# First layer two chunks deep, its input loaded first, the second layer's weights halved beside it, and the norms' powers chunk by chunk

## The chip, the cores and the metric

One core of a Trainium2 chip runs the kernel. The metric is the device time of a run in microseconds (us). The engines are PE (TensorE, matmuls and transposes), ACT (ScalarE), DVE (VectorE), POOL (GpSimd) and SP (SyncE, which here only starts transfers); each works through its own list of instructions in order, and semaphores hold one back until another has done its part. SBUF is the core's working memory, PSUM the small one that PE writes.

## The reference

Four layers act on 16 x 256 tokens of 128 numbers, one after the other. In each, `xn = layernorm(x)` and `x = x + attention(xn) + ffn(xn)`. Layer 0 is the simple one, and the one that the change rebuilds:

```python
xn = _layernorm(x)                       # mean and variance of each token's 128 numbers
q = exp(-square(xn @ Wq + bq) / 2);  k = exp(-square(xn @ Wk + bk) / 2);  v = xn @ Wv + bv
coeff = sum(q * k, over the 8 numbers of a head)
x = x + (coeff * v) @ Wo + bo + xn @ ternary(weight).T * alpha + bias
```

Layer 1 has softmax attention with 16 heads of 64 behind a second norm, and 8 experts of which each token uses two (`w1`, `w3`, `w2`). Layers 2 and 3 have causal attention with 16 heads of 8 and again 8 experts. Layers 1 and 2 norm twice (a layer norm, then an RMS norm or the experts' own layer norm), so their two factors for each token come out of two powers of -1/2.

## The kernel before, in words

The 4096 tokens lie in SBUF as `x`, 32 tiles of 128 tokens; a chunk is four tiles (512 tokens), and there are eight chunks (`NCH`). Every engine has its own function, and each function walks through the stages in the same order: setup, the statistics of the input (N0), layer 0 (L0), and then for each further layer the router's norm and logits (R), the routing (T), attention (A), experts (M) and the addition of their results (C).

**Start.** SP issues, in this order, chunk 0 of `x`, 38 transfers of constants and small vectors (counted by `const_in`), eight transfers of layer 0's weights (`att_in[0]`), chunks 1 to 7 of `x`, the experts' weights of layer 1 (`load2`, `xd_flat`, `flat1`), its attention weights (`region`), and then twelve writes of blank rows to DRAM. DVE's setup waits for the constants and for ACT's sum of the ternary weights; after it DVE waits for all of `x`, takes the statistics of the eight chunks (`measure`, L1799: `bn_stats`, `bn_aggr` and a copy into `mv`), and POOL then makes the norm's factor `rstd` for all 32 tiles in one go (`norms`, L727: L739 adds epsilon, L740 is the power).

**Layer 0** (PE L1570, ACT L859, DVE L2247) is a hardware loop over the eight chunks, and its steps hang on one another within the chunk: DVE normalises four tiles into `xn` (L1816), PE turns them (L1205), ACT copies the result to `xnT` (L852), PE projects q, k, v and the ternary product (into `sco[0]`, `sco[1]`, `pt`, `acc`), ACT squares q and k (L864) and adds v's bias (L867), DVE adds the two squares (L2250), ACT takes the exponential (L870), PE sums over the heads (`ob`, L1577), DVE multiplies by v (L2252), PE applies `Wo` into `acc` (L1579), ACT adds the bias (L857), PE turns the result back (L1211), DVE adds it to `x` (L1830) and measures the new `x` for layer 1. `tmp[:, 0]` holds `xn`, `tmp[:, 1]` holds `yT`, both one deep; the turned tiles of both directions share the bank `misc`.

**Between layer 0 and layer 1.** ACT copies the weights of layer 1 to 16 bit (`split(1)` L844 and L876: four instructions of 128x4096), and DVE takes what the copy lost (L1795 and L2259: four of 128x4096). Beside them POOL makes the two factors of layer 1's norms for all 32 tiles (L739 to L748: seven instructions, two of them powers, each behind the one before). DVE's `router(1)` (L1856) waits for `rstd_made` (L1859), that is for POOL's last instruction. The same POOL function stands at the end of the additions C1 and C2, before the routers of layers 2 and 3.

Of the kernel before, what the change touches and what calls it, by code (L numbers as in the profile page):

```python
# [142 lines left out]
def build_program(nc, A, out):  # L143
    ctx = ExitStack()
    with ctx:
# [192 lines left out]
        x_in = sem("x_in")  # L338
# [15 lines left out]
        w1_high = sem("w1_high")  # L354
        w1_low = sem("w1_low")
# [91 lines left out]
        def split_from(layer):  # L447

            return {1: [(load2[:, :], 0), (xd_flat, 1), (flat1, 2)], 2: [(xd_flat, 0), (load2[:, :], 1)],
                    3: [(xd_flat, 0), (load2[:, :], 2)]}[layer]  # L450

        SPLITS = {1: 3, 2: 5, 3: 7}
# [77 lines left out]
        def _(sp):  # L530
# [11 lines left out]
            load(x[:, 0:TILES, :], x_src[0], x_in)  # L542
# [31 lines left out]
            load(b1_row[0:1, :], A["L1_attn_b_out"].rearrange("(a p) -> a p", a=1), att_in[1])  # L574

# [147 lines left out]
        def _(pool):  # L723
# [3 lines left out]
            def norms(layer):  # L727

                count = 1 + 2 * layer + (5 if layer > 1 else 0) + (5 if layer > 2 else 0)
# [6 lines left out]

                before_stage = {0: "N0", 1: "L0", 2: "C1", 3: "C2"}[layer]
                ln_stats.wait(pool, before_stage, NCH - 1, 8)
                link(pool.tensor_scalar(rstd[:, 0, :], mv[:, :, 1], LN_EPS, None, ALU.add))  # L739
                last = pool.tensor_tensor(rstd[:, 1, :], rstd[:, 0, :], pow_half[:, :], ALU.pow)  # L740
                if layer in (1, 2):
                    link(last)
                    link(pool.tensor_tensor(rstd[:, 2, :], rstd[:, 1, :], rstd[:, 1, :], ALU.mult))
                    link(pool.tensor_tensor(rstd[:, 0, :], rstd[:, 2, :], mv[:, :, 1], ALU.mult))
                    link(pool.tensor_scalar(rstd[:, 2, :], rstd[:, 0, :], RMS_EPS if layer == 1 else LN_EPS,
                                            None, ALU.add))
                    link(pool.tensor_tensor(rstd[:, 0, :], rstd[:, 2, :], pow_half[:, :], ALU.pow))
                    last = pool.tensor_tensor(rstd[:, 3, :], rstd[:, 1, :], rstd[:, 0, :], ALU.mult)  # L748
                link(last)
                pool.sem_inc(rstd_made, 1)  # L750

# [52 lines left out]
            norms(0)  # L804
            pool.sem_inc(done["pool"], 1)
            for layer in (1, 2, 3):
                norms(layer)
# [19 lines left out]
        def _(act):  # L827
# [22 lines left out]
            def turned(stage, i):  # L850
                xn_turned.wait(act, stage, i, 0)
                copy(xnT[:, :], misc[:, :]).then_inc(xT_made.sem, 1)  # L852

            def finish(stage, i):

                acc_full.wait(act, stage, i, 0)
                act.activation(yT, acc[:, :], ACT.Identity, bias=bias0[:, 0:1]).then_inc(yT_made.sem, 1)  # L857

            with act.Fori(0, NCH) as i:  # L859
                turned("L0", i)  # L860
                ch = Chain(act, proj_read_a, "L0", i)
                for n, name in enumerate(("L0_attn_bq", "L0_attn_bk")):
                    proj_full.wait(act, "L0", i, n)
                    ch.last(act.activation((oT[:, 0, :], yT)[n], sco[n][:, :], ACT.Square,  # L864
                                           bias=cols[:, COL[name]:COL[name] + 1]))
                proj_full.wait(act, "L0", i, 2)
                ch.last(act.activation(kT[:, 0, :], pt[:, :], ACT.Identity,  # L867
                                       bias=cols[:, COL["L0_attn_bv"]:COL["L0_attn_bv"] + 1]))
                proj_read_v.wait(act, "L0", i, 0)
                ch.last(act.activation(qT[:, 1, :], qT[:, 0, :], ACT.Exp, scale=-0.5))  # L870
                ch.close()
                finish("L0", i)
# [299 lines left out]
        def _(pe):  # L1172
# [29 lines left out]
            def turn_x(stage, i, dst=misc):  # L1202
                xn_made.wait(pe, stage, i, 3)
                for t in range(TILES):
                    ins = pe.transpose(dst[:, t * P:(t + 1) * P], xn[:, t, :], ident[:, :])  # L1205
                ins.then_inc(xn_turned.sem, 1)

            def finish(stage, i):
                yT_made.wait(pe, stage, i, 0)
# [80 lines left out]
            def experts_pe(layer):  # L1290
# [54 lines left out]
                pe.wait_ge(lo_made, SPLITS[layer])  # L1345
# [224 lines left out]
            with pe.Fori(0, NCH) as i:  # L1570
                turn_x("L0", i)
                xT_made.wait(pe, "L0", i, 0)
                for n, dst in enumerate((sco[0], sco[1], pt)):
                    mm(dst[:, :], w0[:, n, :], xnT[:, :], True, True).then_inc(proj_full.sem, 1)
                mm(acc[:, :], w0f, xnT[:, :], True, False)
                proj_read_a.wait(pe, "L0", i, 3)
# [861 lines left out]
```

## Time and profile before

| | us |
|---|---|
| median of 3 runs (2316.22 to 2329.21) | 2316.62 |
| the profiled execution | 2322.36 |
| its span | 2320.4 |
| PE busy | 1781.7 (77%) |
| DVE busy | 1557.3 (67%) |
| ACT busy | 1218.4 (53%) |
| POOL busy | 1139.4 (49%) |

The span runs from the first to the last instruction of the profiled execution; 2 us lie outside it. Busy shares are means over stages whose limits differ, so they say little about a single stage. The granted clock is PE's: 1.00 stands for 2.4 GHz and 0.50 for 1.2 GHz.

### The profile page before, as it was taken

To read this page: it belongs to the slowest core of one execution; us is meant where nothing else is said; L and a number is where in the kernel's file an instruction comes from. 1 tells how busy PE (TensorE), PEld (TensorE's weight loads), DVE (VectorE), ACT (ScalarE), POOL (GpSimd) and SP (SyncE) were. 2 spreads that over 40 slices of the span, in tenths; PEclk is the share of its full clock that TensorE was granted. 3 is DMA by queue.
4 is the path that set the end of the run, shared out by engine and by line. 5 is a ranking of instruction groups with operands and counts; after the bars stand their busy time and mean duration, and the time that the engine had idled before them with its cause. 6 is when DMAs were issued, how large, how long until landed. Compare 5 with 4: busy or idle time off the path is not lost.

```text
span 2320.4 us, 61783 instructions
## 1 busy us (share of the span) xinstructions
PE 1781.7 (77%) x21198; PEld 1301.0 (56%) x21199; DVE 1557.3 (67%) x3649; ACT 1218.4 (53%) x2607; POOL 1139.4 (49%) x921
## 2 busy tenths in 40 slices
PE   1653599999999978884358888777368888887998
PEld 0222366666666756663336777555245666665666
DVE  2226688878788878887656666576666676664775
ACT  0223277767677765552027777754125666664553
POOL 1004177767455533332219976735006778783551
PEclk9785599999999989997559999899588999997999
DMA  8900000002000001113012211211114444431224
GB/s 231 193 15 0 3 18 17 17 18 85 3 2 2 2 17 46 47 46 90 22 35 62 63 45 51 88 49 52 37 48 116 113 120 128 117 93 44 64 64 121
DMA packets 165195, 138.38 MB, mean 60 GB/s; under 512 B 17128, under 2 KB 151368, under 8 KB 164976
## 3 DMA queue, kind: packets, MB, share of 16 engines
q1 hardware_dynamic: 151312, 107.24, 18.7%
q0 software_dynamic: 11584, 23.91, 3.1%
q10 hardware_dynamic: 2080, 4.19, 0.6%
q8 instruction: 152, 2.49, 0.5%
q14 instruction: 67, 0.55, 0.1%
HBM read 57.84 MB, written 52.01 MB: 47 GB/s over the span
## 4 chain that ended last, share of the span: by engine, by line
PE 49%; DVE 28%; issue 12%; ACT 3%; POOL 3%; DMA 2%; DVEq 1%; SPq 1%; ACTq 0%; POOLq 0%
PE duo L1174 15%; PE mo L1174 8%; PE ob L1174 7%; PE misc L1174 7%; PE acc L1174 6%; DVE nm L2189 5%; PE pt L1174 3%; DVE nmax L2296 3%; DVE v L1981 2%; DVE region L2299 2%; DVE v L1973 1%; DVE nm L2188 1%; POOL rstd L740 1%; DVE stats L1803 1%; DVE v L1985 1%
## 5 line engine op out<-in xcount | busy, mean ns | idle before, releaser
L767 POOL TENSOR_TENSOR v<-v 128x512 f16<-128x512 f32 x256 | 290.4, 1153 | 259.2 <-DVE region L2299 258.9
L797 POOL DMA_INDIRECT results<-probT,dest_no x202 | 217.5, 1077 | 325.0 <-ACT probT L829 284.6
L773 POOL TENSOR_TENSOR v<-v 128x768 f16<-128x768 f32 x128 | 212.7, 1666 | 216.5 <-ACT v L1047 214.0
L1046 ACT ACTIVATE v<-mo 128x384 f32<-128x384 f32 x352 | 174.8, 496 | 137.9 <-PE mo L1174 124.1
L1109 ACT ACTIVATE v<-mo 128x512 f32<-128x512 f32 x256 | 153.4, 599 | 159.3 <-PE mo L1174 159.3
L773 POOL TENSOR_TENSOR wm<-v,wm 128x768 f16<-128x768 f32 x128 | 210.0, 1646 | 53.4 <-ACT wm L1047 51.8
L2296 DVE TENSOR_REDUCE nmax<-duo 128x2 f32<-128x512 f32 x256 | 164.9, 686 | 83.4 <-PE duo L1174 83.4
L2188 DVE TENSOR_REDUCE nm<-duo 128x2 f16<-128x256 f32 x256 | 108.4, 424 | 165.2 <-PE duo L1174 164.0
L1174 PE MATMUL duo<-kT,wm 128*128 128x256 f16 x1212 | 171.2, 278 | 54.8 <-DVE kT L1969 29.0
L1174 PE MATMUL ob<-wm,v 128*128 128x9 f16 (+1 forms) x3552 | 175.8, 187 | 19.7 <-DVE v L1973 16.2
L1174 PEld LDWEIGHTS ob<-wm,v 128*128 128x128 f16 x3552 | 146.4, 97 | 51.8 <-issue 32.2
L2189 DVE TENSOR_REDUCE nm<-duo 128x2 f16<-128x512 f32 x256 | 174.2, 681 | 0.0
L753 POOL DMA_INDIRECT slot_rows<-xd,slot_no x160 | 158.1, 988 | 25.5 <-issue 23.6
L960 ACT ACTIVATE v<-duo,cols 128x256 f32<-128x256 f32 x248 | 103.9, 470 | 104.0 <-PE duo L1174 100.1
L1174 PEld LDWEIGHTS duo<-kT,wm 128*128 x1212 | 112.7, 99 | 81.4 <-issue 66.1
L1110 ACT ACTIVATE v<-mo 128x512 f16<-128x512 f32 x256 | 153.3, 599 | 0.0
L1973 DVE TENSOR_TENSOR v<-v 128x512 f16<-128x512 f32 x202 | 139.3, 690 | 4.4 <-ACT v L829 0.2
L1174 PE MATMUL mo<-qT,kT 64*128 64x256 f16 (+2 forms) x1712 | 137.4, 271 | 1.8 <-ACT wm L1047 1.7
L1253 PE MATMUL pt<-ident,tmp 128*128 128x128 f32 x96 | 24.4, 404 | 144.8 <-DVE tmp L1816 140.1
L739 POOL TENSOR_SCALAR rstd<-mv 128x32 f32<-128x32 f32 x4 | 1.2, 298 | 256.4 <-DVE mv L1811 256.4
L1174 PEld LDWEIGHTS mo<-qT,kT 64*128 64x128 f16 (+1 forms) x1712 | 81.5, 95 | 71.7 <-issue 56.8
L1174 PEld LDWEIGHTS pt<-region,v 128*128 128x128 f16 x3072 | 107.9, 97 | 18.1 <-POOL v L767 1.7
(323 smaller groups left out, 4584.4 us busy)
## 6 DMA issues: line engine op xcount, KB each, us to landing
prob<-slot_rows SPq DMA_DIRECT2D x101, 130.0 KB, 2.2
head_rows<-v SPq DMA_DIRECT2D x96, 128.0 KB, 2.4
load<-wm SPq DMA_DIRECT2D x32, 384.0 KB
qT<-results SPq DMA_DIRECT2D x40, 256.0 KB, 3.0
qT<-wm SPq DMA_DIRECT2D x16, 384.0 KB
slot_rows<-prob SPq DMA_DIRECT2D x4, 1300.0 KB, 19.5
slot_rows<-prob SPq DMA_DIRECT2D x4, 1235.0 KB, 19.6
kT<-head_rows SPq DMA_DIRECT2D x40, 96.0 KB
```

The source lines that it names most:

```text
L753: pool.indirect_dma_start(out=slot_rows[layer], out_offset=bass.IndirectOffsetOnAxis(ap=slot_no[:, j, t:t + 1], axis=0), in_=xd[:, t, :], ...
L767: pool.tensor_tensor(p16[:, p % 2, h, 1, :], p32[:, h, :], p16[:, p % 2, h, 0, :], ALU.subtract)\
L773: pool.tensor_tensor(both[:, 1, :], p32_2[:, p % 2, :], both[:, 0, :], ALU.subtract)\
L797: pool.indirect_dma_start(out=results[layer], out_offset=bass.IndirectOffsetOnAxis(ap=dest_no[:, 2 * b + t:2 * b + t + 1], axis=0), in_=y_ ...
L1046: act.activation(p32_2[:, p % 2, own], src, ACT.Exp)
L1109: act.activation(p32[:, h, :], mo[h][:, :], ACT.Exp)
L1110: act.activation(p16[:, p % 2, h, 0, :], mo[h][:, :], ACT.Exp).then_inc(p_high.sem, 1)
L1174: return pe.matmul(dst, lhsT, rhs, start=start, stop=stop)
L1973: dve.tensor_tensor(hb[:, h, 1, :], hid[:, h, :], hb[:, h, 0, :], ALU.subtract)\
L2188: dve.tensor_reduce(nm_own[:, e % 2, jj, 0, :], duo[:, :, 0:P], AX.X, ALU.max, negate=True)
L2189: dve.tensor_reduce(nm_own[:, e % 2, jj, 1, :], duo[:, :, P:LINE], AX.X, ALU.max, negate=True)\
L2296: dve.tensor_reduce(nmax[:, 2 * (p % 2) + h, :], sco[h][:, :].rearrange("p (q k) -> p q k", q=2), AX.X, ALU.max, negate=True).then_inc(nma ...
```

## The change

- `x` is loaded first, all eight chunks, on four semaphores of two chunks each; the constants follow. DVE takes the input's statistics ahead of its setup.
- Layer 0 is written out instead of looped, and runs two chunks deep: while chunk c goes through the exponential, the head sum and `Wo`, chunk c+1 is normalised, turned and projected. The turned tiles go to `mo[0]`, the squares to `mo[1]` and `probT`, the product to `qT[:, 3]`. The new `x` of a chunk is measured one chunk later.
- The weights of layer 1 are split in 16 pieces of 128x1024: the copies on ACT, the differences on POOL instead of DVE. Two pieces stand behind each of the chunks 2 to 7 of layer 0, four (`load2`, now loaded last) behind the layer.
- POOL makes the norms' factors chunk by chunk (four columns at a time instead of 32), in all four layers; in layer 1 between the pieces. The routers wait for all eight chunks.

**PE in layer 0, one turn of the loop before** (`misc` is the bank of the turned tiles, `duo` and `pt` take q, k and v, `acc` the sum, `ob` the head sum):

```order
L1205 MATMUL misc<-ident,tmp 128x128 x4
L96 REGISTER_ALU
L1174 MATMUL duo<-xnT,qT 128x512 x2
L1174 MATMUL pt<-xnT,qT 128x512
L1174 MATMUL acc<-xnT,kT 128x512
L1174 MATMUL ob<-qT,prob 128x512
L96 ISA
L1174 MATMUL acc<-oT,qT 128x512
L1211 MATMUL misc<-ident,tmp 128x128 x4
```

**and one chunk of it in the changed kernel:**

```order
L1226 MATMUL ob<-qT,prob 128x512
L1259 MATMUL mo<-ident,tmp 128x128 x4
L1226 MATMUL acc<-qT 128x512
L1226 MATMUL duo<-xnT,qT 128x512 x2
L1279 MATMUL misc<-ident,tmp 128x128 x4
L1226 MATMUL pt<-xnT,qT 128x512
L1226 MATMUL acc<-xnT,kT 128x512
```

The tiles of the next chunk are turned (L1259) ahead of `Wo`, and its projections follow directly, with the turning back of the present chunk (L1279) between k and v.

**ACT, one chunk in the middle of the changed layer 0** (`qT<-qT` is the exponential, `xnT<-mo` the copy of the turned tiles, `tmp<-acc` the bias, `mo<-duo` and `probT<-duo` the squares, `kT<-pt` v):

```order
L917 ACTIVATE qT<-qT 128x512
L862 ACTIVATE xnT<-mo 128x512
L921 ACTIVATE tmp<-acc,bias 128x512
L904 ACTIVATE mo<-duo,cols 128x512
L906 ACTIVATE probT<-duo,cols 128x512
L910 ACTIVATE kT<-pt,cols 128x512
L862 ACTIVATE wm<-xd 128x1024 x2
```

The two pieces of weights (`wm<-xd`) stand behind the next chunk's v and ahead of its exponential.

**POOL at the end of the changed layer 0** (rows of the norms of chunks 6 and 7 with the pieces between and behind them; `v<-v` is the first instruction of attention):

```order
L763 TENSOR_TENSOR rstd<-rstd 128x4
L775 TENSOR_TENSOR wm<-region,wm 128x1024 x2
L754 TENSOR_SCALAR rstd<-mv 128x4
L755 TENSOR_TENSOR rstd<-rstd,pow_half 128x4
L758 TENSOR_TENSOR rstd<-rstd 128x4
L759 TENSOR_TENSOR rstd<-rstd,mv 128x4
L760 TENSOR_SCALAR rstd<-rstd 128x4
L762 TENSOR_TENSOR rstd<-rstd,pow_half 128x4
L763 TENSOR_TENSOR rstd<-rstd 128x4
L775 TENSOR_TENSOR wm<-load,wm 128x1024 x4
L792 TENSOR_TENSOR v<-v 128x512 x2
```

Where seven instructions of 128x32 stood once, seven of 128x4 stand eight times; two pieces now precede the last of them, and four follow it.

The core of the diff:

```diff
@@ SP
-            load(x[:, 0:TILES, :], x_src[0], x_in)
+            for c in range(NCH):
+                load(x[:, TILES * c:TILES * (c + 1), :], x_src[c], x_in[c // 2])
             for dst, name in CONSTS:
                 load(dst, A[name], const_in)
...
-            for c in range(1, NCH):
-                load(x[:, TILES * c:TILES * (c + 1), :], x_src[c], x_in)
-            load_up(load2[:, :], A["L1_ffn_w1"], exp_in[1])
             load_up(xd_flat, A["L1_ffn_w3"], exp_in[1])
...
+            load_up(load2[:, :], A["L1_ffn_w1"], exp1_last_in)
@@ split in pieces
+        QUARTER = PIECES * P // 4
+        split1 = [[part for dst, src in ((wm[:, hl, 1, :], xd_flat), (wm[:, hl, 2, :], flat1), (w1[:, hl, :], region[:, :]),
+                                         (wm[:, hl, 0, :], load2[:, :])) for part in quarters(dst, src)]
+                  for hl in range(2)]
+        BESIDE_L0 = {c: range(2 * c - 4, 2 * c - 2) for c in range(2, NCH)}
+        AFTER_L0 = range(12, 16)
@@ POOL
-            def norms(layer):
+            def norm_chunk(layer, c):
...
-                ln_stats.wait(pool, before_stage, NCH - 1, 8)
-                link(pool.tensor_scalar(rstd[:, 0, :], mv[:, :, 1], LN_EPS, None, ALU.add))
-                last = pool.tensor_tensor(rstd[:, 1, :], rstd[:, 0, :], pow_half[:, :], ALU.pow)
+                ln_stats.wait(pool, before_stage, c, 8)
+                link(pool.tensor_scalar(rstd[:, 0, own], var, LN_EPS, None, ALU.add))
+                last = pool.tensor_tensor(rstd[:, 1, own], rstd[:, 0, own], pow_half[:, own], ALU.pow)
...
+            def split1_piece(n):
+                pool.wait_ge(split1_high, n + 1)
+                (low, src), (high, _) = split1[1][n], split1[0][n]
+                pool.tensor_tensor(low, src, high, ALU.subtract).then_inc(split1_low, 1)
...
             norms(0)
+            for c in range(NCH):
+                for n in BESIDE_L0.get(c, ()):
+                    split1_piece(n)
+                norm_chunk(1, c)
+            pool.wait_ge(split1_low, 12)
             pool.sem_inc(done["pool"], 1)
+            for n in AFTER_L0:
+                split1_piece(n)
@@ ACT, layer 0
+            turned0(0)
+            squares0(0)
+            for c in range(NCH):
+                more = c < NCH - 1
+                proj_read_v.wait(act, "L0", c, 0)
+                act.activation(qT[:, 1, :], qT[:, 0, :], ACT.Exp, scale=-0.5).then_inc(proj_read_a.sem, 1)
+                if more:
+                    turned0(c + 1)
+                acc_full.wait(act, "L0", c)
                 act.activation(yT, acc[:, :], ACT.Identity, bias=bias0[:, 0:1]).then_inc(yT_made.sem, 1)
+                if more:
+                    squares0(c + 1)
+                for n in BESIDE_L0.get(c, ()):
+                    split1_piece(n)
             act.sem_inc(done["act"], 1)
-            split(1)
-            act.wait_ge(att_in[1], 16 * N_ATT[1])
-            copy(w1[:, 0, :], region[:, :]).then_inc(w1_high, 1)
+            for n in AFTER_L0:
+                split1_piece(n)
@@ DVE, start and layer 0
+            for c in range(NCH):
+                dve.wait_ge(x_in[c // 2], 32)
+                measure("N0", c)
             dve.wait_ge(const_in, 16 * N_CONST)
...
-            dve.wait_ge(x_in, 16 * NCH)
-            with dve.Fori(0, NCH) as i:
-                measure("N0", i)
-            dve.wait_ge(rstd_made, 1)
-            with dve.Fori(0, NCH) as i:
-                normalise("L0", i, to_xn, 1, 0)
...
-            split(1)
-            dve.wait_ge(w1_high, 1)
-            dve.tensor_tensor(w1[:, 1, :], region[:, :], w1[:, 0, :], ALU.subtract).then_inc(w1_low, 1)
+            normalise0(0)
+            for c in range(NCH):
+                proj_read_a.wait(dve, "L0", c, 1)
+                dve.tensor_tensor(qT[:, 0, :], mo[1][:, :], probT[:, 0, :], ALU.add).then_inc(proj_read_v.sem, 1)
+                if c < NCH - 1:
+                    normalise0(c + 1)
+                proj_full.wait(dve, "L0", c, 3)
+                dve.tensor_tensor(qT[:, 3, :], kT[:, 0, :], ob[:, :], ALU.mult).then_inc(proj_read_v.sem, 1)
+                if c:
+                    x_made.wait(dve, "L0", c - 1)
+                    measure("L0", c - 1)
+                y_turned.wait(dve, "L0", c)
...
+            x_made.wait(dve, "L0", NCH - 1)
+            measure("L0", NCH - 1)
...
-                dve.wait_ge(rstd_made, layer + 1)
+                dve.wait_ge(rstd_made, NCH * (layer + 1))
```

## Rows read from the trace of the kernel before

**Rows 1.** Busy time by stretch: us, PE, PEld, DVE, ACT, POOL, clock, DMA share, GB/s
```profile
52.18:187.93 135.75, 81.39 (x160) 32.83 (x160) 35.94 (x119) 32.34 (x49) 0.00 (x0) 0.81 0.61 99
187.93:214.35 26.42, 0.00 (x0) 0.00 (x0) 19.37 (x17) 12.58 (x4) 23.66 (x7) 0.56 0.00 0
1083.90:1120.70 36.80, 0.00 (x0) 0.00 (x0) 29.52 (x136) 0.00 (x0) 0.00 (x0) 0.50 0.32 93
1120.70:1133.72 13.02, 0.00 (x0) 0.00 (x0) 0.00 (x0) 0.00 (x0) 12.27 (x7) 0.50 0.00 0
1654.70:1660.83 6.13, 0.00 (x0) 0.00 (x0) 0.00 (x0) 0.00 (x0) 5.76 (x2) 0.50 0.00 0
```

**Rows 2.** Timeline of layer 0's last chunk: start, us, engine, line, operation [idle before <-releaser]
```profile
173.32 1.17 DVE L1816 TENSOR_SCALAR tmp<-x,mv,rstd 128x128 f32 x4 [0.48 <-issue]
176.35 3.78 PE L1174 MATMUL duo<-xnT,qT 128*128 128x512 f32 x4 [0.69 <-ACT xnT L829]
...
182.06 0.62 ACT L870 ACTIVATE qT<-qT 128x512 f32<-128x512 f32 x1
183.89 0.69 DVE L2252 TENSOR_TENSOR oT<-kT,ob 128x512 f32<-128x512 f32 x1 [2.31 <-PE ob L1174]
184.64 1.12 PE L1174 MATMUL acc<-oT,qT 128*128 128x512 f32 x2 [0.78 <-DVE oT L2252]
187.24 0.69 DVE L1830 TENSOR_TENSOR x<-x,misc 128x512 f32 x1 [2.66 <-PE misc L1211]
```

**Rows 3.** Timeline of the start
```profile
19.29 4.70 SPq L532 DMA_DIRECT2D x<-in_L_attn_x_dram  x7
21.04 0.31 ACT L833 ACTIVATE prob<-prob 128x128 f32<-128x128 f32 x1 [19.02 <-DMA v<-in_L_attn_w_out_dram]
24.88 0.41 DVE L1787 TENSOR_TENSOR b<-oT,b 8x256 f16<-8x256 f32 x1
52.18 1.20 DVE L1816 TENSOR_SCALAR tmp<-x,mv,rstd 128x128 f32 x4 [6.50 <-POOLq L750]
```

**Rows 4.** Timeline of the norms of layers 1 and 2
```profile
190.00 0.29 POOL L739 TENSOR_SCALAR rstd<-mv 128x32 f32<-128x32 f32 x1 [138.28 <-DVE mv L1811]
214.35 1.11 DVE L1816 TENSOR_SCALAR xd<-x,mv,rstd 128x128 f32<-128x128 f32 x4 [6.21 <-POOLq L750]
1121.15 5.47 POOL L740 TENSOR_TENSOR rstd<-rstd,pow_half 128x32 f32<-128x32 f32 x1
1126.70 0.24 POOL L743 TENSOR_TENSOR rstd<-rstd 128x32 f32<-128x32 f32 x1
```

**Rows 5.** Timeline of PE in layer 3's router
```profile
1689.01 1.88 PE L1174 MATMUL mo<-wm,region 128*128 128x512 f32 x4
```

**Rows 6.** Timeline, copies on ACT of 512 and 4096 columns
```profile
175.70 0.60 ACT L829 ACTIVATE xnT<-misc 128x512 f32<-128x512 f32 x1 [6.29 <-PE misc L1205]
186.38 3.61 ACT L829 ACTIVATE wm<-load 128x4096 f16<-128x4096 f32 x1
```

**Rows 7.** Page, costliest groups on POOL: operation, count, busy and mean ns
```profile
L767 POOL TENSOR_TENSOR v<-v 128x512 f16<-128x512 f32 x256 | 290.4, 1153 | 259.2 <-DVE region L2299 258.9
L773 POOL TENSOR_TENSOR v<-v 128x768 f16<-128x768 f32 x128 | 212.7, 1666 | 216.5 <-ACT v L1047 214.0
```

**Rows 8.** Timeline in layer 1's attention, POOL and DVE
```profile
386.34 2.33 POOL L767 TENSOR_TENSOR v<-v 128x512 f16<-128x512 f32 x2 [1.10 <-DVE region L2299]
387.31 1.95 DVE L1816 TENSOR_SCALAR tmp<-x,mv,rstd 128x128 f32 x4
```

**Rows 9.** Busy time by microsecond in layer 0's last two chunks, clock third from the end
```profile
163.00:164.00 1.00, 1.00 (x3) 0.45 (x2) 0.18 (x1) 0.69 (x1) 0.00 (x0) 0.58 0.00 0
173.00:174.00 1.00, 0.00 (x0) 0.00 (x0) 0.68 (x3) 0.00 (x0) 0.00 (x0) 1.00 0.00 0
174.00:175.00 1.00, 0.45 (x2) 0.45 (x3) 0.49 (x2) 0.00 (x0) 0.00 (x0) 0.53 0.00 0
```

**Rows 10.** Chain of waits, layer 1's attention
```profile
482.64 3.12 issue
```

More of the change, by code:

```diff
@@ L335, in build_program @@
         shared_out = [sco[1], acc]
-        x_in = sem("x_in")
+        x_in = [sem(f"x{n}_in") for n in range(4)]
         const_in = sem("const_in")
@@ L725, in _ @@
             pool.wait_ge(setup_g, 1)
-            def norms(layer):
-                count = 1 + 2 * layer + (5 if layer > 1 else 0) + (5 if layer > 2 else 0)
+            NORM_OPS = (2, 7, 7, 2)
+            def norm_chunk(layer, c):
+                count = 1 + NCH * sum(NORM_OPS[:layer]) + NORM_OPS[layer] * c
                 def link(ins):
@@ new lines, in split1_piece, with turned0 @@
+            def split1_piece(n):
+                if n < 12:
+                    if n == 0:
+                        act.wait_ge(exp_in[1], 16 * 2)
+                    if n == 8:
+                        act.wait_ge(att_in[1], 16 * N_ATT[1])
+                elif n == 12:
+                    act.wait_ge(exp1_last_in, 16)
+                copy(*split1[0][n]).then_inc(split1_high, 1)
+            def turned0(c):
+                xn_turned.wait(act, "L0", c)
+                copy(xnT[:, :], mo[0][:, :]).then_inc(xT_made.sem, 1)
@@ new lines, in squares0 @@
+            def squares0(c):
+                bias = [cols[:, COL[name]:COL[name] + 1] for name in ("L0_attn_bq", "L0_attn_bk", "L0_attn_bv")]
+                proj_full.wait(act, "L0", c, 0)
+                if c:
+                    proj_read_v.wait(act, "L0", c - 1, 0)
+                act.activation(mo[1][:, :], sco[0][:, :], ACT.Square, bias=bias[0]).then_inc(proj_read_a.sem, 1)
+                proj_full.wait(act, "L0", c, 1)
+                act.activation(probT[:, 0, :], sco[1][:, :], ACT.Square, bias=bias[1]).then_inc(proj_read_a.sem, 1)
+                proj_full.wait(act, "L0", c, 2)
+                if c:
+                    proj_read_v.wait(act, "L0", c - 1, 1)
+                act.activation(kT[:, 0, :], pt[:, :], ACT.Identity, bias=bias[2]).then_inc(proj_read_a.sem, 1)
@@ L1567, in attention @@
                     chunk(i, i % 2, i < NCH - 1)
[L1570 to L1576, printed above, removed]
-                mm(ob[:, :], head_sum, qT[:, 1, :], True, True).then_inc(proj_full.sem, 1)
-                proj_read_v.wait(pe, "L0", i, 1)
-                mm(acc[:, :], w0[:, 3, :], oT[:, 0, :], False, True).then_inc(acc_full.sem, 1)
-                finish("L0", i)
+            turn_x0(0)
+            for n in range(3):
+                project0(0, n)
+            direct0(0)
+            for c in range(NCH):
+                more = c < NCH - 1
+                proj_read_a.wait(pe, "L0", c, 3)
+                mm(ob[:, :], head_sum, qT[:, 1, :], True, True).then_inc(proj_full.sem, 1)
+                if more:
+                    turn_x0(c + 1)
+                proj_read_v.wait(pe, "L0", c, 1)
+                mm(acc[:, :], w0[:, 3, :], qT[:, 3, :], False, True).then_inc(acc_full.sem, 1)
+                if more:
+                    project0(c + 1, 0)
+                    project0(c + 1, 1)
+                finish0(c)
+                if more:
+                    project0(c + 1, 2)
+                    direct0(c + 1)
             pe.sem_inc(done["pe"], 1)
             router(1)
-            pe.wait_ge(w1_low, 1)
+            pe.wait_ge(split1_low, 12)
             def w1_block(offset, j):
```

125 lines of the change are left out of this document (65 added, 60 removed).

## The prediction, as it was made before the run

> **What bounds the kernel now.** The slices of the page come first: the change touches the first tenth of the span, where every engine has idle slices, and two short places later. The busy time by stretch [rows 1] shows what these are. From 52.18 to 187.93 us, layer 0, PE is busy 81.4 us, DVE 35.9 and ACT 32.3 of 135.75: together 149.7, so the engines hardly work at the same time, and no engine's work sets the end; the chain within a chunk does. From 187.93 to 214.35 PE does nothing and POOL is busy 23.7 of 26.4: the norms of layer 1. In the same way 13.02 us pass before layer 2's router, and 6.13 before layer 3's, with POOL alone at work. The timeline of the last chunk [rows 2] gives the handoffs of the chain, that of the start [rows 3] what precedes it: DVE's setup ends at 25.29, and the first tile is normalised at 52.18, when POOL's power is there. What lies behind the first router is the same work before and after, and I let it move as a block.
>
> **The start.** Seven transfers of `x` move ahead of the constants. Their issue took 4.70 us [rows 3], so the weights of layer 0, which ACT's sum waits for at 21.04, come 4.7 later, and with them the setup: DVE's last instruction ends at 25.29 + 4.7 = 30.0. The statistics now lie ahead of it. A chunk's take 2.07 (187.93, where the last addition to `x` ends, to 190.00 [rows 2, 4]); eight take 17, and from `x` landing at some 6 us they end at 23; POOL follows a chunk behind. Both are hidden under the wait for the constants. So layer 0 begins at 30.0 instead of 52.18. If issue costs less in an empty queue, it is 1 to 2 us earlier.
>
> **One cycle of layer 0.** In [rows 2] the first exponential of a chunk starts 8.74 after the first normalised tile: 38.7 now. From there I follow the new cycle. Exponential to the end of `acc`: 182.06 to 185.76, 3.70. The changed PE then goes straight on. At 2.4 GHz two products of 512 columns (four passes) take 1.88 in all, a little of it the drain of the last [rows 5]: 0.43 a pass. q and k: 1.72; the four tiles turned back, 0.43; v, 0.86; copying v on ACT, 0.69 and a handoff of 0.04. Sum 3.70 + 3.74 = 7.4 until ACT could take the next exponential. DVE's addition of the squares is ready then too. The turning of the next chunk's tiles and the fourth product (0.86) fall where PE waits.
>
> **The pieces on ACT are not free.** They stand between v and the next exponential, so each is on the chain. 512 columns take 0.60 and 4096 take 3.61 [rows 6]: 1024 by the line between them 1.03 (bounds: a quarter of 3.61, 0.90, and twice 0.60, 1.20). Two make 2.06: 9.5 for the cycles that begin with chunks 2 to 6, 7.4 for the two before. Seven cycles: 62.3. The last exponential starts at 101.0; the addition to `x` follows 5.87 after it (182.06 to 187.93), hence layer 0's own end at 107 and its last statistics at 109.
>
> **POOL's tail.** No row has a power of four columns. Below it is bounded by an eighth of 5.47, 0.68, above by 5.47 [rows 4]. POOL's subtraction went from 1.153 at 512 columns to 1.666 at 768 [rows 7], so 0.13 fixed and 0.0020 a column; I give the power 0.13 more than its eighth: 0.81. The five small instructions take at most the 0.24 of 32 columns [rows 4], I take 0.2; the seven gaps 0.75/8 each (13.02 less 12.27 [rows 1]). One chunk of layer 1: 2 x 0.81 + 1.0 + 0.6 = 3.2; a piece of 1024 columns: 2.18. Per chunk POOL needs 4.4 + 3.2 = 7.6 of 9.5, so it keeps up until the end, where its order counts: the statistics of chunk 6 come behind the last product on DVE (101.0 + 2.5 + 2.1 = 105.6), then norm 6 (108.8), two pieces (113.2), norm 7 (116.4) and a handoff: 116.6. ACT's four remaining copies, 4.1, are over before that.
>
> **What is then late.** The four remaining pieces, 4 x 2.18 = 8.7, stand on POOL right behind the norm, when DVE wants to normalise for the router. In attention [rows 8] four such instructions of DVE took 1.95 instead of 1.17: they began at 387.31, when the first of two subtractions on POOL still had 0.2 to go, and came through only after the second had followed it. So I take DVE to be held for all four: 8.7, bounds 2.2 (in after the first) and 8.7. The Trainium skill (SBUF — State Buffer, Who interferes with whom) says that whichever of the two starts first has the shared port pair for the whole instruction, and the other blocks; by that rule DVE would come in after the first piece, and the sum would be about 6.5 lower.
>
> **The clock.** At 1.2 GHz the same passes take twice as long (3.78 for four, [rows 2], against 1.88). It rose in a stretch without a gap (0.58 in 163 to 164) and fell in an idle one (1.00 with PE idle in 173 to 174, then 0.53 [rows 9]). In the new cycle PE idles under 3 us at a time, while ACT copies. I expect it mostly at 2.4 GHz, with two or three relapses, and add 4 us in all (bounds 0, and the case below).
>
> **Layers 2 and 3.** Only the last chunk's norm is left behind the last statistics: 0.1 + 3.2 + 0.2 = 3.5 instead of 13.02, and 0.1 + 0.2 + 0.81 + 0.4 = 1.5 instead of 6.13. The earlier ones hide under additions of 4.6 a chunk (36.8 by 8 [rows 1]). Gains 9.5 and 4.6.
>
> **Sum.** Router 1 starts in effect at 116.6 + 8.7 + 4 = 129.3 instead of 214.35 [rows 4]: 85.0 less. With 14.1 that is 99.1 off the profiled execution of 2322.36, so 2223.3. That execution stands 5.7 above the median of the runs, 2316.62; against the median the forecast is 2217.5, rounded **2218**.
>
> **Rivals.**
>
> A, slower: a power costs nearly the same for four columns as for 32. At 5.47 each, a chunk of norm takes 13.0 and POOL becomes the bound. Input norms: 8 x 5.9 from 6 us on, 53; then 8 x 13 + 12 x 2.2 = 130: router 1 at 183 + 8.9 = 192, only 22 gained. Layer 2: from the first statistics at 1088.5, 104 us to 1192.5 against 1133.7, 59 lost, so 37 slower even without layer 3: 2354 or more. It decides from a price of about 4 us: POOL is the slower engine from 1.5 to 1.75 on (2 x price + 1.6 against 4.6 a chunk, and with the pieces against 9.5), and then each us of price costs 16 in layer 0, 16 in layer 2 and 8 in layer 3, so 99 are used up some 2.5 later. For it: no row has the small form. Against it: a power takes over 20 times a product at the same 32 columns, so it is work per column. Chance 4%.
>
> B: the pieces hold DVE inside layer 0 as well. DVE's four normalising instructions begin about when ACT begins its copies and need 1.17; POOL's first piece starts 1.1 after that. If the last one comes too late, it waits for two pieces, until 1.13 + 4.36 = 5.5, and the product behind it on DVE, wanted at 2.06 + 0.62 + 1.16 = 3.8, is 1.7 late: five times, 8.5, 2226. For it: [rows 8] and a margin of a tenth of a us. Against it: the order of the starts. Chance 17%. The Trainium skill (Perfetto Trace Analysis, Optimizing Scalar/DVE Operations) warns that moving work between these two engines might not help, as they share a read port; in this case it would be this loss.
>
> C: PE stays at 1.2 GHz through layer 0. The head sum and `Wo`, two passes each, cost 0.86 more each, q and k 1.9, the turning 0.4, v 0.9: 4.9 a cycle, 34 over seven, in place of the 4: 2248. For it: the gap in every cycle. Against it: from `acc` to the fourth product PE has over 9 us of unbroken work at that clock, and layer 0 before warmed within its chunk. Chance 8%.
>
> D: written-out code arrives late. At 482.64 PE stood still for 3.12 with nothing to wait for [rows 10]. Once per chunk that is 25: 2243. For it: the loop becomes straight code while transfers fill the queues (DMA share 0.61 [rows 1]). Against it: only one such stall in layer 1's stretch per turn of a long loop. Chance 6%.
>
> **How the numbers follow.** The forecast's own case has 62%, some other course 3%. Its own range: down to 2204 (DVE in after the first piece -6.5, no relapse -4, cheaper issue and pieces -3) and on to 2195 for 1 us of error in each cycle; upward the same error and B give 2235, C and D 2248. So the range is 2195 to 2250, which leaves out A and the worst of the rest. A measurement of this kernel tells about 1% (23 us) from no change. B, C and D remain faster by more than that, and so faster has 94%, within 1% has 2%, slower 4%.
>
> **What would show it.** Right: DVE's first tile near 30 us; exponentials 7.4 apart, then 9.5; DVE's first router instruction held until POOL's last piece; 1.5 to 4 us between the last statistics and the routers of layers 2 and 3. Wrong: powers above 1.5 us; exponentials 11 or more apart with POOL's piece inside DVE's normalising (B), with the clock at 0.50 (C), or with idle time that nothing released (D); a later start than 32.

## The result and the profile after

The changed kernel takes 2218.87 us (median of ten runs, 2212.95 to 2229.53), the kernel before 2323.45 beside it (ten runs, 2316.22 to 2329.21): a ratio of 0.9561, 95% interval 0.9538 to 0.9584. The forecast was 2218. Its profiled execution took 2214.9 with a span of 2213.1, against 2320.4 before.

The busy time by stretch comes first again; the columns are those of [rows 1]: layer 0, what lies between it and DVE's second group of the router, and the two waits before the routers of layers 2 and 3.

```profile
30.30:112.35 82.05, 63.77 (x160) 28.45 (x160) 33.52 (x119) 42.07 (x61) 42.43 (x58) 0.87 1.17 234
112.35:129.56 17.21, 0.00 (x0) 0.00 (x0) 11.06 (x18) 3.77 (x4) 16.18 (x15) 0.50 0.54 77
1025.57:1029.47 3.90, 0.00 (x0) 0.00 (x0) 0.01 (x2) 0.00 (x0) 3.12 (x7) 0.50 0.00 0
1553.38:1555.01 1.63, 0.00 (x0) 0.00 (x0) 0.00 (x1) 0.00 (x0) 1.26 (x2) 0.50 0.00 0
```

Layer 0 takes 82.05 us instead of 135.75, with ACT and POOL carrying 10 and 42 us more in it. Before, the busy times of PE, DVE and ACT added up to 150 in 136 us; now those of four engines add up to 182 in 82. The stretch behind the layer is still POOL's (16.18 busy of 17.21).

The timeline of ACT, the exponential of chunks 2, 3, 4 and 7 (start, us, engine, line, operation):

```profile
53.06 0.62 ACT L917 ACTIVATE qT<-qT 128x512 f32<-128x512 f32 x1
62.29 0.62 ACT L917 ACTIVATE qT<-qT 128x512 f32<-128x512 f32 x1
72.75 0.62 ACT L917 ACTIVATE qT<-qT 128x512 f32<-128x512 f32 x1
...
104.12 0.62 ACT L917 ACTIVATE qT<-qT 128x512 f32<-128x512 f32 x1
```

A cycle is 7.34 us without pieces (the exponentials of chunks 0 and 1 stand at 38.37 and 45.72), 9.23 in the first that has two, and 10.46 in the four behind it. One of those, from the timeline of all engines:

```profile
81.08 1.11 DVE L1898 TENSOR_SCALAR tmp<-x,mv,rstd 128x128 f32<-128x128 f32 x4
81.31 1.99 ACT L862 ACTIVATE wm<-v 128x1024 f16<-128x1024 f32 x2
82.44 4.21 POOL L775 TENSOR_TENSOR wm<-v,wm 128x1024 f16<-128x1024 f32 x2 [1.43 <-ACT wm L862]
83.21 0.62 ACT L917 ACTIVATE qT<-qT 128x512 f32<-128x512 f32 x1
83.88 1.75 PE L1226 MATMUL ob<-qT,prob 128*128 128x512 f32 x2 [2.33 <-ACT qT L917]
```

The exponential waits for the two pieces in front of it on ACT (1.99), PE idles 2.33 before the head sum (`ob`), and the head sum takes 1.75. The clock says why (by microsecond; third number from the end):

```profile
83.00:84.00 1.00, 0.12 (x1) 0.13 (x2) 0.00 (x0) 0.82 (x2) 1.00 (x1) 1.00 1.19 218
84.00:85.00 1.00, 1.00 (x2) 0.40 (x3) 0.00 (x0) 0.00 (x0) 1.00 (x2) 0.62 1.30 160
85.00:86.00 1.00, 1.00 (x4) 0.58 (x3) 0.33 (x1) 0.00 (x0) 1.00 (x1) 0.50 1.32 190
...
87.00:88.00 1.00, 1.00 (x3) 0.34 (x2) 0.69 (x6) 0.12 (x1) 0.00 (x0) 0.67 1.14 227
```

Behind the gap the clock falls from 1.00 to 0.50, that is from 2.4 to 1.2 GHz, and comes back within 87 to 88, when PE has been busy throughout since the head sum. The same happens behind all five gaps of 2.33 in the layer: four lengthen a cycle, the fifth lies in the last chunk. DVE's normalising has 1.11 and is over before POOL's pieces begin.

The tail, from the timeline:

```profile
109.31 0.23 POOL L754 TENSOR_SCALAR rstd<-mv 128x4 f32<-128x4 f32 x1 [1.75 <-DVE mv L1857]
...
113.11 4.20 POOL L775 TENSOR_TENSOR wm<-region,wm 128x1024 f16<-128x1024 f32 x2 [0.18 <-POOL rstd L763]
...
114.03 1.22 DVE L1857 COPY mv<-stats 128x8 f32<-128x8 f32 x1
121.20 8.35 POOL L775 TENSOR_TENSOR wm<-load,wm 128x1024 f16<-128x1024 f32 x4 [0.27 <-POOL rstd L763]
121.32 8.32 DVE L1898 TENSOR_SCALAR xd<-x,mv,rstd 128x128 f32<-128x128 f32 x4 [3.55 <-POOLq L841]
129.56 1.10 DVE L1898 TENSOR_SCALAR tmp<-x,mv,rstd 128x128 f32<-128x128 f32 x4
```

Norm 6, two pieces, norm 7, and then DVE's first four instructions of the router take 8.32 beside POOL's four pieces of 8.35, where the next four take 1.10. The second group starts at 129.56; before it stood at 215.38 (1.03 behind the first tile of [rows 4]): 85.8 gained. Of these, 21.9 come before layer 0, 53.7 in it and 10.2 behind it.

**The whole difference, stage by stage.** From the two profiles: 85.8 up to that point, 9.9 in the additions before layer 2 and the wait behind them (49.82 to 39.95), 5.1 in those before layer 3 (32.76 to 27.70). These are the places that the change names, 100.8 together. The rest of layer 1 is 8.6 shorter (868.5 to 860.0), that of layer 2 is 3.5 longer, layer 3 is 1.5 shorter. Sum 107.4, the 107.3 between the spans.

### The profile page after: what moved, and what is told of

It is laid out like the page before. It is cut to its first block, busy times and chain, and to the rows that moved or that the text cites. A ratio compares the mean times of both kernels' runs of the same rounds, so it can differ in the third digit from the quotient of the medians.

```text
span 2213.1 us, 61720 instructions
## 1 busy us (share of the span) xinstructions
PE 1761.8 (80%) x21198; PEld 1295.7 (59%) x21199; DVE 1543.5 (70%) x3645; ACT 1219.1 (55%) x2619; POOL 1194.6 (54%) x1063
## 4 chain that ended last, share of the span: by engine, by line
PE 49%; DVE 29%; issue 12%; ACT 3%; DMA 2%; POOL 2%; DVEq 1%; SPq 1%; ACTq 0%; POOLq 0%
PE duo L1226 15%; PE mo L1226 8%; PE ob L1226 8%; PE misc L1226 7%; PE acc L1226 6%; DVE nm L2272 5%; PE pt L1226 3%; DVE nmax L2380 3%; DVE v L2064 2%; DVE region L2383 2%; DVE v L2056 1%; DVE nm L2271 1%; DVE v L2068 1%; DVE x L2134 1%; DVE kT L2052 1%
## 5 line engine op out<-in xcount | busy, mean ns | idle before, releaser
L1226 PEld LDWEIGHTS pt<-region,v 128*128 128x128 f16 x3072 | 107.4, 97 | 17.4 <-POOL v L792 1.7
L1226 PE MATMUL pt<-region,v 128*128 128x65 f16 x3072 | 114.4, 193 | 1.8 <-POOL v L792 1.8
```

What stands on the lines that cost most here:

```text
L1226: return pe.matmul(dst, lhsT, rhs, start=start, stop=stop)
```

## Experiments

A second run differs from a first by up to 17 us in the ten runs above, so small effects are read from the timelines, and the ratio to the kernel before, with its 95% interval, stands beside them. Steps of 0.001 in the ratio are 2.3 us. The edits are shown shortened to what they move.

### The last pieces later

```diff
-            for n in AFTER_L0:              # POOL, behind layer 1's norm
-                split1_piece(n)
+            xn_made.wait(pool, "R1", NCH - 1, 7)
+            for n in AFTER_L0:
+                split1_piece(n)
```

> POOL's last four pieces wait until DVE has normalised the last tile for layer 1's router. Theory (DVE's four instructions of 8.32 us were held by POOL's pieces): the first group takes about 1.1 us beside an idle POOL and the second begins near 122.4 instead of 129.56; the pieces then fall partly into the 6 us in which DVE waits for the router's logits and hold the routing by 2 to 3 us; net 4 to 5 us below the changed kernel (2218.9), so about 2214. Rival (the first group was slow for another reason, code or data that came late behind the norm): it still takes about 8 us, and the time is 2219 or above.

2215.11 us, ratio 0.9536 (0.9514 to 0.9558), against 0.9561 for the change. Timeline of DVE and POOL:

```profile
120.13 1.11 DVE L1900 TENSOR_SCALAR xd<-x,mv,rstd 128x128 f32<-128x128 f32 x4 [3.55 <-POOLq L835]
...
144.18 8.36 POOL L775 TENSOR_TENSOR wm<-load,wm 128x1024 f16<-128x1024 f32 x4 [24.43 <-DVE tmp L1900]
...
150.91 0.42 DVE L1928 TENSOR_REDUCE sc<-qT 128x32 f32<-128x256 f32 x1 [0.18 <-DVE qT L1958]
151.36 1.46 DVE L1929 TENSOR_TENSOR qT<-qT,sc 128x256 f32<-128x256 f32 x1
```

The first group takes 1.11 with POOL idle, and the second begins at 121.16. So it was the pieces that held DVE, for 7.2 us. In their new place they meet DVE's wait for the logits and cost it 1.0 (1.46 instead of 0.42). From the router to layer 1's first chunk it is 50.1 instead of 56.3. The intervals of the two ratios overlap; the gain of 6 is shown by the timeline, not by the times. In this profile the clock stayed at 2.4 GHz behind two of the five gaps of 2.33, and those cycles took 9.23.

### The pieces in ACT's gaps

```diff
 ACT, chunk c:
   activation(qT[:, 1, :], qT[:, 0, :], Exp)
+  split1_piece(BESIDE_L0[c][0])
   turned0(c + 1)
+  split1_piece(BESIDE_L0[c][1])
   acc_full.wait(act, "L0", c); activation(yT, acc)
   squares0(c + 1)
-  for n in BESIDE_L0.get(c, ()): split1_piece(n)
```

> The two pieces of a chunk on ACT move from behind v to the places where ACT waits for PE: one behind the exponential, one behind the copy of the turned tiles. Theory (the pieces stood on the chain and made the gap in which PE's clock fell): exponentials about 7.4 us apart from chunk 2 on instead of 10.46, of which 2 is the pieces and 1 the clock; layer 0's own end about 15 us earlier, but POOL with 7.8 a chunk becomes the bound, so the router begins 12 to 15 us earlier: 2204 to 2207. Rival 1 (the clock falls anyway): 8.4 apart, 2209. Rival 2 (POOL without a pause now holds DVE's normalising and the copy of the statistics inside layer 0): 9.5 or more apart, 2214 or above.

2215.69 us, ratio 0.9532 (0.9517 to 0.9547). Timeline:

```profile
61.59 0.62 ACT L917 ACTIVATE qT<-qT 128x512 f32<-128x512 f32 x1
62.27 1.12 PE L1228 MATMUL ob<-qT,prob 128*128 128x512 f32 x2 [0.44 <-ACT qT L917]
...
72.91 1.78 DVE L1859 COPY mv<-stats 128x8 f32<-128x8 f32 x1
...
90.96 0.62 ACT L917 ACTIVATE qT<-qT 128x512 f32<-128x512 f32 x1
```

Every cycle is 7.34 (39.57 to 90.96 in seven): the same twelve pieces cost nothing, PE's gap is 0.44 instead of 2.33, and the clock stands at 1.00 from 60 to 84 us. POOL is now the bound (7.3 busy of every 8), and the copy of the statistics waits for its pieces (1.78 instead of 0.17). The router begins 71.4 behind the first exponential instead of 83.0, so 11.6 are gained, just under the 12 to 15 expected; DVE's first group is still held (8.32). The times show some 7 of them: 2204 to 2207 was expected, and the interval overlaps that of the change.

### All pieces behind the layer

```diff
-BESIDE_L0 = {c: range(2 * c - 4, 2 * c - 2) for c in range(2, NCH)}
-AFTER_L0 = range(12, 16)
+BESIDE_L0 = {}
+AFTER_L0 = range(16)
```

POOL reports the layer done behind its twelfth piece.

> No piece stands beside layer 0: all 16 come behind it, twelve before DVE may touch their source. Theory: exponentials 7.35 us apart in all cycles at 2.4 GHz, the last at 53.1 + 5 x 7.35 = 90 instead of 104.1, norm 7 done at about 101; then twelve pieces of 2.1 on POOL, so the router's first group is through only near 135 instead of 129.6: 5 to 6 us slower than the changed kernel, about 2225. Rival (the pieces cost beside the layer as much as behind it, since they lay on ACT's chain for 14 us): no difference, 2217 to 2221.

2228.53 us, ratio 0.9584 (0.9564 to 0.9604): some 5 slower than the change, as expected, though the intervals overlap. Exponentials 7.34 apart, the last at 90.65; then POOL's pieces from 102.49 to 136, and DVE's first group again held (timeline of POOL and DVE):

```profile
127.66 8.48 POOL L775 TENSOR_TENSOR wm<-load,wm 128x1024 f16<-128x1024 f32 x4 [0.18 <-POOL wm L775]
...
127.85 8.37 DVE L1900 TENSOR_SCALAR xd<-x,mv,rstd 128x128 f32<-128x128 f32 x4
```

So the pieces made the seven cycles 14.4 us longer (65.75 against 51.40), and putting them beside the layer was still worth more than that: the second group of the router begins at 136.15 here, at 129.56 in the change.

### Filling PE's gap

```diff
 PE, before the wait for the exponential of chunk c > 1:
+  for n in range(2):
+      mm(ob[:, :], head_sum, xnT[:, :], True, True)   # overwritten by the head sum
```

> Before each wait for the exponential, from chunk 2 on, PE does two more products of 512 columns into the bank of the head sum (their result is overwritten); they need 1.7 us at 2.4 GHz, and PE's gap was 2.3. Theory (the gap lets the clock fall, and the low clock at a cycle's start costs 1.0 to 1.1 us a cycle): head sum 1.1 instead of 1.5 to 2.1, exponentials 9.4 apart instead of 10.46, the last at about 100 instead of 104.1 and the router 5 to 6 us earlier: about 2213. Rival (the cycle is set by ACT's pieces alone, or the extra products delay the head sum): 10.4 or more apart, 2219 or above.

2220.79 us, ratio 0.9559 (0.9537 to 0.9581): no difference in the time, where 2213 was expected. Timeline:

```profile
74.15 0.62 ACT L917 ACTIVATE qT<-qT 128x512 f32<-128x512 f32 x1
74.82 1.13 PE L1226 MATMUL ob<-qT,prob 128*128 128x512 f32 x2 [0.61 <-ACT qT L917]
```

The gap is 0.61, the head sum takes 1.13, and the cycles with pieces are 9.23 to 9.24 instead of 10.46: the low clock made the 1.23. In one cycle the extra products themselves cost 1.0 (10.24 from chunk 2 to 3: no piece had opened a gap before chunk 2's head sum). From the first exponential to the router it is 78.1 instead of 83.0. That these 4.9 do not show in the times is within the spread of the later layers: in this profile layer 1 from the router to its additions took 874.0 against 868.2.

### Norms of layers 2 and 3 in one go

```diff
 norm_chunk(layer, c):
+  if layer > 1 and c < NCH - 1: return
-  own = slice(TILES * c, TILES * (c + 1))
+  own = slice(0 if layer > 1 else TILES * c, TILES * (c + 1))
```

> In layers 2 and 3 alone, the norm's factors are made for all 32 columns in one go again, behind the last chunk's statistics. Theory (a power costs by the column, and only the last chunk's 3.2 us were left on the path): DVE waits 13.0 us before layer 2's router instead of 3.9, and 6.1 before layer 3's instead of 1.6; 13 to 14 us slower than the changed kernel, about 2232. Rival (the powers beside the additions hold DVE, so part of the gain was given back there): the additions become shorter by some us, and the loss is 8 us or less.

2236.24 us, ratio 0.9623 (0.9598 to 0.9648): 14 slower than the change. Timeline of DVE before the two routers:

```profile
1041.72 1.11 DVE L1901 TENSOR_SCALAR xd<-x,mv,rstd 128x128 f32<-128x128 f32 x4 [13.06 <-POOLq L844]
...
1568.12 1.12 DVE L1901 TENSOR_SCALAR xd<-x,mv,rstd 128x128 f32<-128x128 f32 x4 [6.13 <-POOLq L844]
```

The additions with the wait behind them take 49.0 and 32.2 instead of 39.95 and 27.70. The rival falls: from the first addition to the last statistics it is 35.95 without powers beside them and 36.05 with them.

### The start undone

```diff
 SP:
-  for c in range(NCH): load x chunk c
+  load x chunk 0
   constants, layer 0's weights
+  for c in range(1, NCH): load x chunk c
 DVE:
-  statistics of x, setup, normalise0(0)
+  setup, statistics of x, normalise0(0)
```

> The order of the start is undone: chunk 0 of x, the constants and the weights of layer 0, then chunks 1 to 7, and DVE takes the statistics behind its setup (still written out, with the powers chunk by chunk). Theory: DVE's setup ends near 25.3, the eight statistics of 1.69 follow without a gap, and the first normalised tile comes at 39 to 40 instead of 30.3: 8 to 10 us slower, about 2228. Rival (before, the start at 52.18 was set by the landing of x): the first tile at 45 or later, 15 us or more slower.

2231.75 us, ratio 0.9597 (0.9578 to 0.9617): 8 slower; the interval just touches that of the change, the timeline shows 9. The eight statistics run without a long gap from 25.48 to 39.44, and the first row of layer 0 is:

```profile
39.35 1.11 DVE L1896 TENSOR_SCALAR tmp<-x,mv,rstd 128x128 f32<-128x128 f32 x4
```

So of the 21.9 us by which layer 0 begins earlier, 9.0 are the order of loads and statistics. The other 12.8 are read from rows, not undone one by one: 6.50 of wait for the powers of 32 columns [rows 3], 3.0 by the statistics written out (13.96 for the eight instead of 16.95), and 3.25 because the first statistics no longer wait for all of `x`. Timeline of the kernel before:

```profile
28.73 0.87 DVE L1803 BATCH_NORM_STATS2 stats<-x 128x6 f32 x4 [3.44 <-DMA x<-in_L_attn_x_dram]
```

### One chunk deep

```diff
 PE, chunk c:
   head sum
-  turn_x0(c + 1)
   Wo
-  project0(c + 1, 0); project0(c + 1, 1)
   finish0(c)
-  project0(c + 1, 2)
+  turn_x0(c + 1)
+  for n in range(3): project0(c + 1, n)
   direct0(c + 1)
 DVE, chunk c:
   sum of squares
-  normalise0(c + 1)
   product
-  measure("L0", c - 1)
   addition to x
+  measure("L0", c)
+  normalise0(c + 1)
```

ACT copies and squares chunk c + 1 behind chunk c's bias in the same way; the pieces stay where they are.

> Layer 0 stays written out with its pieces beside it, but one chunk deep: the next chunk is normalised only when the new x of this one has been measured. Theory (the depth is what the layer gained): exponentials 17 us apart as in the loop before (135.75 by 8), 17 to 19 where ACT has pieces, so layer 0 takes 55 to 63 us longer and the time is 2274 to 2282. Rival (writing the loop out gave much of it): 14 us apart or less, 2250 or below.

2292.70 us, ratio 0.9854 (0.9826 to 0.9881): 68 slower than the change, more than expected, and more than the 53.7 that layer 0 gained, since it now carries the pieces too. Exponentials 16.5 apart without pieces, 18.6 and then 20.3 to 20.6 with them:

```profile
111.00 0.62 ACT L917 ACTIVATE qT<-qT 128x512 f32<-128x512 f32 x1
...
123.44 3.78 PE L1225 MATMUL duo<-xnT,qT 128*128 128x512 f32 x4 [0.69 <-ACT xnT L862]
...
131.44 0.62 ACT L917 ACTIVATE qT<-qT 128x512 f32<-128x512 f32 x1
```

Writing the loop out alone is worth about 0.6 a cycle (the last exponentials of the loop are 17.1 apart). The depth is worth 9 to 10, and the clock is part of it: one deep, the four passes of q and k take 3.78, two deep 1.88. To the loop's cycle I had added the pieces' 2.0 at most; most of the further 2 is the clock again. Without pieces the head sum and `Wo` take 1.13 each, behind the gap that the pieces make 1.51 and 2.08.

### The two moves together, one chunk earlier

```diff
 with the edits of the first two experiments:
-BESIDE_L0 = {c: range(2 * c - 4, 2 * c - 2) for c in range(2, NCH)}
+BESIDE_L0 = {c: range(2 * c - 2, 2 * c) for c in range(1, NCH - 1)}
```

> The two moves of pieces_late and pieces_in_gaps together, and the pieces begin one chunk earlier (chunks 1 to 6), so that POOL has only norms left at the end of layer 0. Theory: exponentials 7.35 apart throughout, the last near 90.9; POOL, without a pause from about 50 us on, ends norm 7 at 103 to 105, the first router group of DVE takes 1.1, and the second begins near 105 to 106 instead of 129.56; 1 to 2 us are lost in the routing. About 23 us below the changed kernel: 2194 to 2198. Rival 1 (POOL in a row holds DVE's normalising inside layer 0): exponentials 8.5 or more apart, 2203 or above. Rival 2 (the weights land after 47 us, so ACT waits in chunk 1): one cycle of 10 us or more, 2200.

2200.16 us (2193.84 to 2205.68), ratio 0.9463 (0.9439 to 0.9486): 23 below the change, as expected (the median is 2 above the 2194 to 2198), and the two intervals lie apart. Exponentials 7.34 apart throughout, the last at 91.27, which leaves neither rival. POOL, without a pause from 51.47, bounds the end of the layer:

```profile
107.38 0.20 POOL L763 TENSOR_TENSOR rstd<-rstd 128x4 f32<-128x4 f32 x1
107.97 1.12 DVE L1902 TENSOR_SCALAR xd<-x,mv,rstd 128x128 f32<-128x128 f32 x4 [7.37 <-POOLq L835]
```

That is 3 later than expected, since a chunk costs POOL 8.0 and its first norm stands before its first piece.

### Factors for two chunks at a time

```diff
 with the edits of the last experiment, norm_chunk(layer, c):
+  if layer == 1 and c % 2 == 0: return
+  wide = 2 if layer == 1 else 1
-  own = slice(TILES * c, TILES * (c + 1))
+  own = slice(TILES * (c + 1 - wide), TILES * (c + 1))
```

> As gaps_early_late, but layer 1's factors are made for two chunks at a time (eight columns, 28 instructions instead of 56). Theory (a power costs 0.41 us plus 0.158 a column, by the line through 1.04 at 4 and 5.46 at 32): the power of eight columns takes 1.67; POOL needs 6.7 us a chunk instead of 8.0 and is no longer the bound in layer 0, so the last factors come 5 us behind the last statistics and DVE's first router instruction begins near 104 instead of 107.97: 3 to 4 us below gaps_early_late, about 2196. Rival (the price goes in steps or by the instruction): another power, and with 2.1 or more (twice that of four columns) the start stays at 107 or later.

2204.86 us, ratio 0.9470 (0.9451 to 0.9488): no better. The price was as expected, 1.67, and POOL had pauses. But in two cycles its pieces now ran beside DVE's normalising: in the first they began 0.84 ahead of it. Timeline:

```profile
67.28 4.22 POOL L778 TENSOR_TENSOR wm<-v,wm 128x1024 f16<-128x1024 f32 x2
...
68.12 3.97 DVE L1905 TENSOR_SCALAR tmp<-x,mv,rstd 128x128 f32<-128x128 f32 x4
68.36 0.62 ACT L922 ACTIVATE qT<-qT 128x512 f32<-128x512 f32 x1
...
78.75 0.62 ACT L922 ACTIVATE qT<-qT 128x512 f32<-128x512 f32 x1
...
94.13 1.67 POOL L765 TENSOR_TENSOR rstd<-rstd,pow_half 128x8 f32<-128x8 f32 x1
```

DVE's four instructions took 3.97 instead of 1.11, the turning on PE waited for them, and this cycle became 10.39. In the other, DVE's four took 3.00 and the cycle 8.18. The 3.9 lost used up what the cheaper norms gained: DVE's first router instruction stands at 107.54, where 104 was expected and 107.97 had been. This is rival B of the prediction, in another kernel. The Trainium skill (Perfetto Trace Analysis, Optimizing Scalar/DVE Operations) warns that moving work between these two engines might not help; this trace agrees, while that of the change shows such a loss only behind the layer.

### The two kernels profiled again

Nothing is edited.

> The kernel before, unchanged, profiled once more. From DVE's first router instruction of layer 1 to its first addition in C1, the profile of before shows 869.6 us; the profiles with the new first layer, less what POOL held DVE at the router, 861 to 867. Theory (spread between executions, as its runs go from 2316 to 2330): this second profile has a length of 862 to 872, not the same again to 1 us. Rival (the change shortens layer 1's attention and experts too): 868 to 871 again, and the unchanged changed kernel 859 to 863.

> The changed kernel, unchanged, profiled once more. Theory (spread between executions): layer 1 from the router to C1 differs from the first profile's 868.2 (861 without the hold) by up to 6 us; exponentials 7.35 apart, then 9.2 to 10.5, with the number of cycles at 10.46 between two and five, since the clock did not fall at the same chunk in the profiles so far. Rival (each stage repeats): 868 within 1, four cycles of 10.46.

2325.86 and 2231.28 us, one run each. Layer 1, from the router to its additions, takes 868.0 in the second profile of before (869.6 in the first) and 871.1 in that of the change (868.2; 863.9 and 861.0 without the hold). The cycles are the same as in the first profile, four of 10.46; with the last pieces later there had been two. This lies between my two theories, and the parts of the layer differ. Its attention varies by some us. Its experts do not: from the first to the last placement of results they take 211.2 and 211.3 before, 206.0 and 205.8 after. That part is no spread, so the rival holds for the experts. All nine profiles of the experiments agree with the change (205.7 to 206.1), also one deep, with the pieces behind the layer, with whole norms and with the old start; so none of these makes it. Layer 2, in turn, took 3.5 us longer in the first pair of profiles and 4.8 in the second. In layer 3 the changed kernel's own two profiles differ by 11.8, most of the 16 between their spans. One group of DVE in layer 1's experts shortens by nearly as much as they do. Groups by line in that stretch, before:

```profile
L1990 DVE TENSOR_SCALAR dest_f<-prob,tile_e 128x2 f32<-128x2 f32 x37 | 12.2, 329 | 7.5 <-DVE dest_no L1999 7.4
```

And after (busy us, mean ns of one, idle before it):

```profile
L2073 DVE TENSOR_SCALAR dest_f<-prob,tile_e 128x2 f32<-128x2 f32 x37 | 9.5, 256 | 5.3 <-DVE dest_no L2082 5.2
```

2.7 less busy and 2.2 less idle, in code that the change does not touch; before, every second tile was longer, by some 0.35. Why is open, and no run tries it.

## Why the prediction held, and where it missed

**Start of layer 0, 30.0.** Measured 30.30: DVE's setup ended at 30.26, and x's statistics and powers were hidden as said.

**The cycle, 7.4 and 9.5.** 7.34 and, at 2.4 GHz, 9.23 (two pieces in 1.99 instead of 2.06). That the pieces are on the chain is shown by moving them (7.34 in every cycle).

**The clock, 4 us, as two or three relapses.** Size and count were too small: the clock fell behind all five gaps. That lengthened the last four cycles (4 x 1.23), and the last chunk, from its exponential to the addition to `x`, took 8.23 instead of 5.87. The filled gap shows the cause. What the path to the router saw of it was near 5.9 (four cycles and 0.95 in the last head sum); the cheaper cycles gave 1.5 back.

**POOL's tail.** The power of four columns, my estimate of 0.81, measured 1.04: this term was mis-sized by a quarter. I had taken the fixed part from a subtraction (0.13); from the rows of 4, 8 and 32 columns (1.04, 1.67, 5.46) it is 0.41 with 0.158 a column. A chunk's factors took 3.62 instead of 3.2. The order norm 6, two pieces, norm 7 was as predicted, and so the router could begin at 121.32 against 120.6.

**DVE held by the last pieces, 8.7.** It was held for 7.2 (8.32 less 1.11), and not at all once the pieces were moved. The timeline of the single instructions shows how:

```profile
121.20 2.12 POOL L775 TENSOR_TENSOR wm<-load,wm 128x1024 f16<-128x1024 f32 x1 [0.27 <-POOL rstd L763]
121.32 2.08 DVE L1898 TENSOR_SCALAR xd<-x,mv,rstd 128x128 f32<-128x128 f32 x1 [3.55 <-POOLq L841]
123.28 2.12 POOL L775 TENSOR_TENSOR wm<-load,wm 128x1024 f16<-128x1024 f32 x1
123.33 2.15 DVE L1898 TENSOR_SCALAR xd<-x,mv,rstd 128x128 f32<-128x128 f32 x1
```

One instruction of DVE comes through at the end of each piece, and the next finds the next piece already begun. POOL loses nothing by it: its four take 8.35, as four did beside an idle DVE with all pieces behind the layer. The prediction's own row fits the same reading [rows 8]: DVE's four end 0.59 behind POOL's second instruction, which is the time of two, so POOL's two had held one each. The Trainium skill (SBUF — State Buffer, Who interferes with whom) gives the shared port pair to whoever issues first, for the whole instruction. The trace agrees with that, instruction by instruction; the sum that I drew from the rule beside it (all four of DVE's in after the first piece, 6.5 lower) was wrong, as in the trace each DVE instruction waits anew. The same section names the forms that can use the pair: tensor_scalar and copy, and a tensor_tensor with both inputs in SBUF, but no reduction. The trace agrees: held were the TENSOR_SCALARs, the COPY of the statistics (1.22 instead of 0.17) and a TENSOR_TENSOR in SBUF (1.46 instead of 0.42), while a reduction took its 0.42 beside a piece.

**Layers 2 and 3, 9.5 and 4.6.** 9.9 and 5.1; undone, they cost 9.0 and 4.5 again.

**Rivals.** A is out: powers cost 1.04. B did not happen here, since POOL's piece began 0.2 to 0.3 after DVE's last normalising instruction had ended, as the order of the starts said; the norms in pairs show what it costs where a piece begins first. C happened for a part of each late cycle only. D did not: no exponential was late with nothing to wait for.

**The block behind the router** is the step that failed. I let layers 1 to 3 move unchanged. Layer 1's experts became 5.3 shorter, in both profiles of either kernel, and layer 2 some 4 longer; in sum the block was 6.6 shorter in the first pair of profiles and 4.3 longer in the second. My correction to the median failed as well: I took the profiled execution to stand 5.7 above the median, from three runs; the median of ten is 2323.45, 1.1 above that execution. By the medians the change brought 104.6 where I had 99.1: 1.7 of the difference lies in the places that the change names (100.8 in the profiles), the other 3.8 behind them, and no profile says where. Too low a base and too small a gain cancel, so the nearness of 2218 to 2218.87 is partly luck; the terms were good to about 2 us.

**What stays argued.** No run undoes the powers by chunk in layers 0 and 1 alone, or gives the differences back to DVE. Their share is read from the rows above.

## What to carry to other kernels

Where an engine's in-order list gets extra work, put each piece where that engine already waits inside the cycle, not behind its last result: the same twelve copies made layer 0's cycles 14.4 us longer there and no longer at all in the gaps. Before moving elementwise work to GpSimd, list which of VectorE's instructions run at that moment: in these traces a TENSOR_SCALAR, a COPY or a TENSOR_TENSOR with both inputs in SBUF was held until the GpSimd instruction beside it ended, and a shift of 1 us decided whether that happened within a cycle. And take a median from more than three runs before you hang a sum on it.

## What the runs showed of the hardware

- A power on POOL took 1.04, 1.67 and 5.46 us at 4, 8 and 32 columns, which is 0.41 and 0.158 a column; a subtraction of 1024 columns took 2.12.
- Beside four POOL subtractions of 2.09, four DVE instructions that otherwise take 1.11 together took 8.32, each ending with one of POOL's; POOL's four took 8.35, as without them. The recorded time of the waiting instruction contains its wait.
- PE's clock fell to 1.2 GHz behind all five gaps of 2.33 us in the changed layer 0, in both of its profiles, and behind three of five such gaps with the last pieces later; it stayed at 2.4 GHz where the gaps were 0.44 and 0.61. A cycle that began at 1.2 GHz took 1.23 longer.
- A DVE instruction of two columns in untouched code took 329 ns on average before and 256 after. The cause is open.
